# One layer stack on one core: the places of an expert round are read first, and the first attention's start and end are re-ordered

## The diff under test

In the expert rounds VectorE loads the three expert numbers and reads the places of all three tiles at the top of the round; it signals "where" after the reduction, and the copy to integers, with its wait for the store of the round before, goes into "result". The three residual operations stand between places and results. Pool no longer waits for "where".

In the first attention Pool computes the root of the first statistics ahead of the maximum over partitions, and the first normalisation stands ahead of the set-up of the exponential. Taylor steps have one side, up to a transposition in the last; seven steps instead of four run in the lead-in. The four steps behind the last chunk become a list of their own, with the output jobs of the last half batch first, and statistics of the last routing group inside it.

```diff
-            for m in (A, AT):
-                v_steps.chain(e, e.tensor_tensor(m[:, :, :], m[:, :, :],
-                                                 fac[:, 0, :].unsqueeze(2).to_broadcast([P, NROT, P]), ALU.mult))
...
+            v_steps.chain(e, e.tensor_tensor(AT[:, :, :], AT[:, :, :],
+                                             fac[:, 0, :].unsqueeze(2).to_broadcast([P, NROT, P]), ALU.mult))
+            e.tensor_copy(M[:, :, :], ident[:, None, :].to_broadcast([P, NROT, P])).then_inc(exp_in, 1)
...
-            if step < TAYLOR:
+            if step < TAYLOR and side:
+                e.tensor_copy(MT[:, :, :], b).then_inc(a_vread, 1)
+            elif step < TAYLOR:
...
+            if step == TAYLOR - 1 and side:
+                for x in range(NROT):
+                    last = e.transpose(b[:, x * P:(x + 1) * P], M[:, x, :], ident[:, :])
+                return last
+            left, right = (AT, M) if step < TAYLOR else ((MT, M), (M, MT))[side]
...
-        FIRST_STEP, LAST_STEP = -GROUP, CHUNKS + GROUP
+        FIRST_STEP, LAST_STEP = -GROUP, CHUNKS
...
+        for at, T in (("statistics after", 27), ("roots", 28), ("normalise", 28), ("fx", 28), ("fa", 29), ("choose", 29), ("fc", 30)):
             A_ROUTE[3, at] = T
...
+        A_ROUTE[4, "statistics after"] = 31
+        FOLDS = {28: (0, 1, 2), 29: (3, 4), 30: (5, 6, 7)}
+        EARLY = 2 * GROUP - 1
...
+            steps = [T + EARLY] if T >= 0 else ([0], [1, 2], [3, 4], [5, 6])[T - FIRST_STEP]
+            exps = [("ex", s, 0) for s in steps if s < EXP_STEPS] + [("ex", s, 1) for s in steps if TAYLOR - 1 <= s < EXP_STEPS]
...
+        DRAIN = [("cen", LAST), ("var", LAST), ("b", LAST), ("fx", 4, 0), ("a", LAST), ("fa", 4, 0), ("fa", 4, 1), ("fc", 4, 0)]
...
+            a_gpsimd_rstd(e, 0)
             e.wait_ge(norm_row, 1)
             e.partition_all_reduce(norms[:, :], norm[:, :], P, bass.bass_isa.ReduceOp.max).then_inc(norm_all, 1)
-            a_gpsimd_rstd(e, 0)
...
-            scatter(e, NEXT - 2, 0, 2)
-            roots(e, NEXT - 1)
-            scatter(e, NEXT - 2, 1, 2)
+            scatter(e, 3, 0, GROUP)
+            roots(e, 4)
+            a_gate_o(e, LAST)
+            scatter(e, 3, 1, GROUP)
+            a_o_rstd(e, LAST)
+            scatter(e, 3, 2, GROUP)
+            roots(e, 5)
+            scatter(e, 3, 3, GROUP)
+            scatter(e, 4)
...
+            a_normalise(e, 0)
             expm_vector(e)
...
+            a_vector_read(e, ("var", LAST))
+            a_vector_read(e, ("b", LAST))
+            route_normalise(e, 4, 0)
+            a_vector_read(e, ("fx", 4, 0))
+            a_vector_read(e, ("a", LAST))
+            a_read(e, "a", LAST)
+            route_statistics(e, 5)
+            route_variances(e, 5)
+            v_steps.chain(e, e.tensor_scalar(mixh[:, :], mixb[:, :], 0.5, None, ALU.mult))
+            e.memset(rstd2[:, :], 0.0).then_inc(begins[0], 1)
+            for x in range(2):
+                a_vector_read(e, ("fa", 4, x))
+            route_choose(e, 4)
+            route_normalise(e, 5, 0)
+            a_vector_read(e, ("fc", 4, 0))
...
                     for k in range(DEPTH):
                         self.ready.wait(e, i, k)
                         pass_wait(e)
-                        self.where.wait(e, i, k)
-                        pass_wait(e)
...
-                    st(e.tensor_reduce(DTF[:, k, :, :], DT[:, :, :, :], AX.X, ALU.add))
-                    self.back[k].wait(e, i, -1)
-                    e.tensor_copy(DTI[:, k, :], DTF[:, k, :, 0]).then_inc(self.where.sem, 1)
+                    e.tensor_reduce(DTF[:, k, :, :], DT[:, :, :, :], AX.X, ALU.add).then_inc(self.where.sem, 1)
                     self.where.wait(e, i, k)
-                def result(i, k):
+                def result(i, k, x):
                     self.yjob.wait(e, i, k)
                     pass_wait(e)
-                    x = e.value_load(EI[0:1, bass.ds(i * DEPTH + k, 1)], min_val=0, max_val=EXPERTS - 1)
                     e.tensor_tensor(YT[:, :, :], bank[6 + k % 2][:, 0:TILE].rearrange("p (a n) -> p a n", n=P),
                                     b2all[:, bass.ds(x, 1), :].to_broadcast([P, 2, P]), ALU.add).then_inc(self.yread.sem, 1)
+                    self.back[k].wait(e, i, -1)
+                    pass_wait(e)
+                    v_steps.add(e.tensor_copy(DTI[:, k, :], DTF[:, k, :, 0]))
...
-                def tiles(i):
-                    place(i, 0)
-                    place(i, 1)
-                    result(i, 0)
-                    place(i, 2)
-                    result(i, 1)
-                    result(i, 2)
+                def places(i):
+                    xs = [e.value_load(EI[0:1, bass.ds(i * DEPTH + k, 1)], min_val=0, max_val=EXPERTS - 1) for k in range(DEPTH)]
+                    for k in range(DEPTH):
+                        place(i, k)
+                    return xs
...
                 with e.Fori(0, PIECES) as i:
                     v_steps.loop(i, PER + 3)
-                    tiles(i)
+                    xs = places(i)
                     ts = bass.ds(i * GROUP, GROUP)
                     v_steps.add(e.tensor_tensor(X[:, ts, :], X[:, ts, :], AB[:, ts, :], ALU.add))
                     st(e.tensor_tensor(TMP[:, :, :], AB[:, ts, :], mixa[:, None, :].to_broadcast([P, GROUP, P]), ALU.mult))
                     st(e.tensor_reduce(ZA[:, ts], TMP[:, :, :], AX.X, ALU.add))
+                    results(i, xs)
```

More of the change, by code:

```diff
@@ L224, in expm_vector @@
                 n //= 2
-            for m in (A, AT):
-                v_steps.chain(e, e.tensor_tensor(m[:, :, :], m[:, :, :],
-                                                 fac[:, 0, :].unsqueeze(2).to_broadcast([P, NROT, P]), ALU.mult))
-            for m, last in ((M, False), (MT, True)):
-                ins = e.tensor_copy(m[:, :, :], ident[:, None, :].to_broadcast([P, NROT, P]))
-                ins.then_inc(exp_in, 1) if last else v_steps.chain(e, ins)
+            v_steps.chain(e, e.tensor_tensor(AT[:, :, :], AT[:, :, :],
+                                             fac[:, 0, :].unsqueeze(2).to_broadcast([P, NROT, P]), ALU.mult))
+            e.tensor_copy(M[:, :, :], ident[:, None, :].to_broadcast([P, NROT, P])).then_inc(exp_in, 1)
         def expm_vector_step(e, step, side, b):
-            a_done(e, "ex", step, 1)
+            a_done(e, "ex", step, side if step < TAYLOR else 1)
             m = (M, MT)[side]
             b = b[:, 0:NROT * P].rearrange("p (j n) -> p j n", n=P)
-            if step < TAYLOR:
+            if step < TAYLOR and side:
+                e.tensor_copy(MT[:, :, :], b).then_inc(a_vread, 1)
+            elif step < TAYLOR:
                 e.scalar_tensor_tensor(out=m[:, :, :], in0=b, scalar=inv[:, step:step + 1],
@@ L247, in expm_tensor_step @@
         def expm_tensor_step(e, step, side, b):
[L248 to L254, removed]
+            if step == 0:
+                e.wait_ge(exp_in, 1)
+            elif step < TAYLOR:
+                a_read(e, "ex", step - 1 + side, 0)
+            elif side == 0:
+                a_read(e, "ex", step - 1, 1)
+            if step == TAYLOR - 1 and side:
[3 more added lines that the diff above has]
+            left, right = (AT, M) if step < TAYLOR else ((MT, M), (M, MT))[side]
             for x in range(NROT):
@@ L371, in build @@
                 A_ROUTE[g, at] = T + TPB * g
[L372 to L375, removed]
+        for at, T in (("statistics", 24), ("roots", 25), ("normalise", 25), ("fx", 25), ("fa", 26), ("choose", 26), ("fc", 27),
+                      ("scatter0", 28), ("scatter1", 29), ("scatter2", 30)):
             A_ROUTE[2, at] = T
-        for at, T in (("scatter0", 32), ("scatter1", 33), ("scatter2", 34)):
+        for at, T in (("statistics after", 27), ("roots", 28), ("normalise", 28), ("fx", 28), ("fa", 29), ("choose", 29), ("fc", 30)):
             A_ROUTE[3, at] = T
-        for at, T in (("statistics", 32), ("roots", 32), ("normalise", 33), ("fx", 33), ("fa", 34), ("choose", 34), ("fc", 35)):
-            A_ROUTE[4, at] = T
+        A_ROUTE[4, "statistics after"] = 31
+        FOLDS = {28: (0, 1, 2), 29: (3, 4), 30: (5, 6, 7)}
+        EARLY = 2 * GROUP - 1
         def a_route(T, at):
@@ L392, in a_jobs @@
                 jobs.append(("kv", T))
-            first = T - FIRST_STEP
-            if first < EXP_STEPS:
-                jobs += [("ex", first, 0), ("ex", first, 1)]
+            steps = [T + EARLY] if T >= 0 else ([0], [1, 2], [3, 4], [5, 6])[T - FIRST_STEP]
+            exps = [("ex", s, 0) for s in steps if s < EXP_STEPS] + [("ex", s, 1) for s in steps if TAYLOR - 1 <= s < EXP_STEPS]
+            if T >= 0:
+                jobs += exps
             if k == 0:
@@ L403, in a_jobs @@
                 jobs += [("a", n - 1)] * behind + [("g", n + 1)] * ahead
+            if T < 0:
+                jobs += exps
+            jobs += [("fold", q) for q in FOLDS.get(T, ())]
             for kind in ("fx", "fa", "fc"):
```

(65 more changed lines are left out.)

## What the kernel has to compute

```python
x = x + attn_a(_layernorm(x), ...)      # x is (4, 1024, 128); chunked linear attention, 16 heads
x = x + ffn(_layernorm(x), ...)         # mixture of experts
x = x + attn_b(_layernorm(x), ...)      # softmax attention
x = x + ffn(_layernorm(x), ...)
# attn_a, per chunk of 128 tokens
scores = einsum('bhid,bhjd->bhij', qi, ki) * mask
o = einsum('bhij,bhjd->bhid', scores, vi) + lam_q * einsum('bhid,bhde->bhie', qi, kv)
kv = lam_c * kv + einsum('bhid,bhie->bhde', ki * lam_k, vi)
...
o = (o - mu) * rsqrt(var + EPS) * gamma + beta
return o * sigmoid(x @ Wg1 @ Wg2) @ Wo
# ffn: D 128, E 8 experts, top 2 of them, DF 512, NROT 3
xn = layernorm(x);  abel = gelu(xn @ abel_w + abel_b)
tw, ti = top_k(xn @ gate_w_moe + gate_b_moe, 2);  tw = softmax(tw)
h = gelu(xn @ w1[e] + b1[e]);  eo = h @ w2[e] + b2[e];  moe = sum over the two experts
rot = expm(gens[0]) @ expm(gens[1]) @ expm(gens[2]);  nonabel = moe @ rot
g = sigmoid(concatenate([abel, nonabel]) @ mix_w + mix_b)
return residual + abel * (1 - g) + nonabel * g
```

## The kernel as it stood

| | before |
|---|---|
| profiled execution, time | 1482.03 us |
| its span | 1479.8 us, granted clock 0.9 |
| busy: TensorE, VectorE, ScalarE, Pool | 1129.8, 802.9, 760.2, 408.7 us |
| first attention: scores of the second chunk start | 40.15 us |
| first attention: last output step on X starts; the expert layer's begin is signalled | 329.84; 334.09 us |
| end of the expert table that the loads wait for (L1224) | 361.72 us |
| expert round with L1268 to L1270, from one third result (L1245) to the next | 16.3 us |
| expert round without them, the same (522.43 to 536.54) | 14.1 us |

### One profiled run, no edit

How to read it: one execution, slowest core, us unless ns; L and a number is a source line. 1 busy time by engine, 2 the same in 40 slices (tenths; PEclk the granted TensorE clock), 3 DMA queues, 4 the chain that set the end, 5 groups by cost and what they waited for, 6 DMA issues and landing times. The chain is left out here.

```text
span 1479.8 us, 26560 instructions
## 1 busy us (share of the span) xinstructions
PE 1129.8 (76%) x8300; PEld 663.4 (45%) x8301; DVE 802.9 (54%) x2401; ACT 760.2 (51%) x1150; POOL 408.7 (28%) x389
## 2 busy tenths in 40 slices
PE   3998877772778784369899989998999854787880
PEld 2565545561667674123233223322333223676770
DVE  2777768664355544666335535553554543555546
ACT  2232221214344342068799878987899882443440
POOL 2222362644244343210001102210220522343441
PEclk9999999875899998679999999999999986999995
DMA  6010000115332333521300220023000143323325
GB/s 219 2 46 1 9 25 5 50 69 206 103 104 94 100 120 124 175 79 61 141 3 1 100 103 18 17 100 103 21 13 1 35 155 108 104 94 100 116 97 183
DMA packets 79624, 118.55 MB, mean 80 GB/s; under 512 B 13952, under 2 KB 53664, under 8 KB 78560
## 3 DMA queue, kind: packets, MB, share of 16 engines
q1 hardware_dynamic: 65784, 90.19, 18.0%
q0 software_dynamic: 9088, 20.00, 4.0%
q10 hardware_dynamic: 4648, 7.01, 1.6%
HBM read 59.53 MB, written 42.23 MB: 69 GB/s over the span
## 5 line engine op out<-in xcount | busy, mean ns | idle before, releaser
L1923 PE MATMUL pairC<-EX,V9b 128*9 128x512 f32 x2048 | 275.7, 611 | 4.5 <-DVEq L1845 2.0
L1122 POOL DMA_INDIRECT placed<-YG,DTI x156 | 157.8, 1011 | 273.8 <-DVE DTI L1238 200.0
L1624 ACT ACTIVATE EX<-pairA 128x1024 f32<-128x1024 f32 x171 | 179.1, 1047 | 28.0 <-DVE pairA L1804 16.1
L1624 ACT ACTIVATE EX<-pairB 128x1024 f32<-128x1024 f32 x170 | 178.0, 1047 | 27.0 <-DVE pairB L1804 18.9
L1624 ACT ACTIVATE EX<-pairJ 128x1024 f32<-128x1024 f32 x171 | 179.0, 1047 | 23.8 <-DVE pairJ L1804 12.4
L868 POOL DMA_INDIRECT routed<-XNR,DI x128 | 125.4, 980 | 209.7 <-DVE XNR L1004 174.6
L1350 PE MATMUL pairC<-w2r,HT 128*128 x1248 | 165.4, 289 | 12.9 <-issue 12.4
L1350 PEld LDWEIGHTS pairC<-w2r,HT 128*128 128x128 f32 x1248 | 160.0, 203 | 21.5 <-issue 18.8
L1147 ACT ACTIVATE XGT<-pairJ,lnbT,lngT 128x256 f32<-128x256 f32 x78 | 43.9, 563 | 196.5 <-PE pairJ L1333 196.3
L1188 ACT ACTIVATE HT<-pairA,WT 128x256 f32<-128x256 f32 x208 | 85.2, 470 | 60.8 <-PE pairA L1340 60.5
L1333 PE MATMUL pairJ<-ident,XG 128*128 128x128 f32 x156 | 35.2, 310 | 92.3 <-DMA WT<-W 92.3
(11 more groups left out here) (360 smaller groups left out, 2068.5 us busy)
## 6 DMA issues: line engine op xcount, KB each, us to landing
WT<-W SPq DMA_DIRECT2D x78, 258.0 KB, 2.6
XG<-routed SPq DMA_DIRECT2D x78, 144.0 KB, 2.3
O<-placed SPq DMA_DIRECT2D x8, 1056.0 KB, 9.1
QB<-spreadQ SPq DMA_DIRECT2D x16, 512.0 KB, 5.7
spreadQ<-QS SPq DMA_DIRECT2D x12, 512.0 KB, 5.0
KAb<-spreadK SPq DMA_DIRECT2D x12, 512.0 KB, 5.2
spreadK<-QS SPq DMA_DIRECT2D x9, 512.0 KB, 5.4
W<-in_w_dram SPq DMA_DIRECT2D x2, 2048.0 KB
```

The costliest lines, as they stand in the source:

```text
L1122: e.indirect_dma_start(out=placed, out_offset=bass.IndirectOffsetOnAxis(ap=DTI[:, k, a:a + 1], axis=0), in_=YG[:, k, a, :], in_offset=None ...
L1624: e.activation(EX[:, N % 6, :], pairs3[N % 3][:, :], ACT.Exp).then_inc(b_exp, 1)
L1923: last = e.matmul(bank[6 + U % 2][PART * r:PART * r + D + 1, :], VB[:, i % 2, g, R * s + r, :], EX[:, (2 * T + r // 2) % 6, 512 * (r % 2): ...
```

## A guess before measuring

The prediction took a ring through VectorE, SyncE's load and TensorE's transposition to bound the expert rounds. Gains of 37 (rounds), 5, 5 and 10 us (first attention) sum to 57, less 10 for new gaps: 1440 us, range 1412 to 1466.

## Measured

The kernel now needs 4.8% less time.

The kernel takes 1415.38 us (median of 4 runs, 1413.55 to 1419.41) against 1487.43 us before. The ratio is 0.9518, with a 95% interval of 0.9497 to 0.9539: 4.8% faster, 72 us. The forecast was 1440 us, and 1412 to 1466.

The account below looks back on a forecast made before the run.

Parts of the forecast that it names:

- the round is a ring from VectorE's results and places over the load of the next tile to TensorE's transposition: Expert rounds: bound by this ring, not by TensorE; its transposition waits 92.3 us over 26 rounds; some 37 us less.
- the wait for the store leaves the places: Expert rounds: the wait for the store (2.49 us) leaves the places, so second and third tiles' loads go out earlier.
- three loads of an expert number ahead of the first place: Top of each expert round: three loads, 0.8 us each, delay the first tile load, nearly eating what the results gain.
- the first attention gives 5 us at its start, 5 in its chunks, 10 at its end: First attention: 5 us from earlier normalisation, 5 from one-sided steps in chunks, 10 from waits gone at the end.
- 10 us taken off, since closed gaps open others: Whole kernel: 10 us taken off the sum of 57 us, as VectorE becomes the limit in the rounds.
- The way to a slower kernel: Rounds, lead-in: number loads lengthen the ring 2.4 us in 26 rounds, lead-in delays chunks; about 1500 us; chance slower 0.05.

## Afterwards

### Why the forecast's range held and its cause did not

**The outcome.** 1440 us was forecast and 1415.4 us measured: 72 us less than before, not 47. That is inside the range of 1412 to 1466, with 3 us to spare at its low end. The direction and the place of most of the gain (the expert rounds) were right. The rest of this part tells what the gain came from.

**The main cause.** The length of a round is set by a ring, a closed chain of waits. Before, VectorE was the pace-maker of an expert round, and 2.49 us of its round (55.2 us in all) were a wait for SyncE ahead of copying the second tile's places to integers. SyncE passed on that the rows of the round before were stored only after it had issued the load of the next round's first tile, which itself waited for the signal of the first place. With the rounds wholly as before and the first attention as changed the kernel took 1469.4 us; with only the signal of the places moved ahead of that wait (the copy then waits inside the result, and Pool no longer waits for the signal) it took 1431.1 us. That is 38 of the rounds' 54 us. The other 16 to 19 us came with the new order (all places first, then the residual operations, then the results): 1411.9 us with the expert numbers still loaded in the results, 1415.4 us with them at the top. The parts do not simply add up: with the early signal and all places first, but the residual operations left behind the results, the kernel took 1469.9 us, so reading all places first pays only if the residual operations leave their place behind the results too.

**Step: the round is a ring from VectorE's results and places over the load of the next tile to TensorE's transposition, which waits 92.3 us for it in all.** This is where the forecast failed. Those 92.3 us of TensorE's waits were real, and the ring did not run through them. When TensorE was given filler work in that gap (six transpositions whose output is not used), with the rounds as before, its product for the third tile took 2.05 instead of 3.07 us and the round stayed at 16.3 us, the kernel at 1469.8 us. In the kernel before itself the same product took 2.05 us in 8 of the 16 rounds with residual operations and over 3 us in the others, and all lasted 16.1 to 16.5 us. The row that told the truth was the wait on VectorE. Its results waited for TensorE's products for 12.0 us in 78 tiles by the profile; ahead of each stood about 1 us of number loading. So VectorE was busy, held up by itself, or waiting for SyncE's answer to its own signal nearly all round.

**Step: the wait for the store leaves the places.** The forecast named it and gave it no term of its own: the 16 rounds with residual operations were to gain 2.1 us each by taking these out of the ring, and the others 0.4 us, 37 us in all. Measured were 3.05 and 0.8 us, 53 us in all. That moving the residual operations alone, with the wait still there, would have saved nothing is argued and was not run: in a chain that is VectorE's own, work moved within the round still takes its time. With the wait gone they count, as the round can then run from the third tile's product over VectorE, SyncE and the load back to TensorE: with the early signal, the old order and the operations behind the third result a round took 14.05 us, after the whole change 13.25 us.

**Step: three loads of an expert number ahead of the first place cost 0.8 us each and nearly eat what the results gain.** The size was about right: 2.76 us of idle time stand there, against 0.55 us before, and putting the loads back into the results gave 1411.9 against 1415.4 us, intervals overlapping (0.9469 to 0.9537 and 0.9497 to 0.9539).

**Step: the first attention gives 5 us at its start, 5 in its chunks, 10 at its end.** The total was about right, 18 us by the kernel with the rounds as before and 14 to 17 us up to the first expert result in seven traces with the new first attention. Its parts were not. At the start the normalisation came 13 us earlier (11.63 for 24.58) but the first mask 0.6 us later (38.26 for 37.62), as Pool's maximum over partitions slipped from 11.57 to 21.72 and the exponential behind it; in the other six traces the maximum came at 19.17 to 21.69 and the first mask between 1.9 us earlier and 0.6 us later than before. The chunks gave 7.6 us. From the last copy of O to the first expert result it was 7.2 us less, 5.2 us of them up to the last step on X. No variant took these parts one by one, so the split is read from traces and not tested.

**Step: 10 us taken off, since closed gaps open others.** No new gap was found that cost time; without this term the forecast would have been 1430 us. It is part of why the measured time lies near the edge of the range; the larger part are the 16 us that the rounds gave beyond the forecast. The stretch between the layers was 3.7 us longer in the profiled run, but it lies between 676 and 682 us in all eight traces, and no cause was found.

**The way to a slower kernel** (1500 us, by number loads in the ring and a longer lead-in) did not happen. The real risk lay next to it: with all places at the top and the residual operations left behind the results the kernel took 1469.9 us, all 54 us lost. Of the 3.75 us that most such rounds got longer (3.4 us as a mean), 2.1 us are the operations and 1.5 us the third tile's product at a granted clock of 0.56 (3.53 for 2.05 us) after 2.77 us of idle time; with twelve such transpositions in the gap the product ran at 1.00 and the round took 15.5 instead of 17.0 us, the kernel 1461.0 us. The Trainium skill, "TensorE: Matmul & The Clock Gate", section "HAM oscillation — how this bites in real kernels", describes the pattern: an engine that waits for a DMA in each pass starts the next pass at the low clock. These traces agree for the third tile's product, in 14 of the 16 rounds with these operations; the work behind it ran at 1.00 again.

**What bounds a round now** was only read, not tested: in a round of 13.3 us TensorE is busy 12.3 us and waits 0.88 us once, for the third tile's load, and VectorE waits for TensorE ahead of the third result.

### What to carry to other kernels

Find the ring's engine by asking which engine hardly ever waits for another's result, not which one shows the longest wait, and count a wait for an answer to the engine's own signal as its own: before the change, TensorE's 92 us of waits for loads were slack. Signal a resource as free when it has been read, ahead of any wait that belongs to another resource, above all where the engine that answers works in order. And if a ring runs through TensorE, keep its idle gaps short: the 2.1 us put there cost 3.75 us in most rounds.

### What the runs showed of the hardware

- **Pool's maximum over partitions has a long idle time on either side that moves with it.** In the kernel before, 6.29 us of "issue" (time in which Pool waited for nothing that the profile shows) stood ahead of it and 11.20 us between it and the next operation, a root. With the root put first, 10.13 us stood ahead of the maximum, though its input had been ready since 8.4 us, and 11.46 us behind it. In seven traces with that order it was 7.63 to 10.13 us ahead and 7.52 to 12.10 us behind. For the gap behind, four of them name a ScalarE operation as what ended it, but Pool's program waits there only for weights, whose loads had been issued by 4.0 us; the other three say "issue". Whichever came second paid, so moving the root forward moved the price from the normalisation to the exponential. The cause is not shown. The Trainium skill, "GPSIMD Engine Reference", section "2.1 Instruction dispatch", says that the first call to a freshly loaded Pool kernel costs about 6 us without a visible instruction. Such a price would be of the kind seen here, and 6.29 us is near it, but the other gaps are longer, and there is one on the way back as well.
- **VectorE's load of a number into a register** for an address costs about 1 us where it stands alone (0.99 to 1.25 us of idle time ahead of the operation that uses it) and 2.76 us for three in a row, with the loop's own turn in it, which alone stood at 0.55 us before. None of it shows as busy time.
- **The clock.** The third tile's product took 2.05 us at a granted clock of 1.00, and 3.07 to 3.53 us at 0.63 to 0.56, a mix of 2.4 and 1.2 GHz. The idle time just ahead did not decide this alone. In the kernel before, TensorE stood idle for 1.46 to 2.06 us, worked 0.44 us and stood idle for another 0.7 us ahead of it in 16 rounds; in 8 of them the product took 2.05 us, in 8 over 3 us, and among the fast ones were gaps of 1.97 and 2.06 us. Where the first gap was 2.18 to 2.84 us (12 rounds, residual operations behind the results) the product was slow each time; where filler work left a gap of 0.83 to 1.19 us (16 rounds, rounds as before) it was fast each time.
